# Columns and x of four far panels in one 2.5 MB transfer, in a normalised adjacency product on eight cores

**Profiler page.** How to read it: one execution, slowest core, us unless ns; L and a number is a source line. 1 busy time by engine, 2 the same in 40 slices (tenths; PEclk the granted TensorE clock), 3 DMA queues, 4 the chain that set the end, 5 groups by cost and what they waited for, 6 DMA issues and landing times.

```text
span 829.3 us, 3153 instructions; the slowest of 8 cores (825.8 to 829.3 us)
## 1 busy us (share of the span) xinstructions
PE 358.1 (43%) x612; PEld 155.0 (19%) x612; DVE 283.2 (34%) x195; ACT 256.2 (31%) x307; POOL 192.9 (23%) x136
## 2 busy tenths in 40 slices
PE   0205343354434352524325353536253433359875
PEld 0102111111111111202112111112121111124354
DVE  0244233333333333323333333333232333334354
ACT  0033232333333332323333333333232333353344
POOL 0894212121212112121212121221212121230001
PEclk9956658665677677775766677666776586869998
DMA  8999999999999999999999999999999999999992
GB/s 263 335 342 345 344 339 344 344 349 342 345 348 337 345 348 341 346 345 343 344 341 345 343 350 341 345 340 349 340 352 342 343 341 343 347 343 347 347 335 108
DMA packets 25940, 278.48 MB, mean 336 GB/s; under 512 B 2880, under 2 KB 3008, under 8 KB 11328
## 3 DMA queue, kind: packets, MB, share of 16 engines
q1 hardware_dynamic: 25488, 277.49, 97.4%
q10 hardware_dynamic: 432, 0.79, 0.4%
HBM read 277.22 MB, written 1.05 MB: 336 GB/s over the span
## 4 chain that ended last, share of the span: by engine, by line
DMA 87%; DVE 8%; SPq 3%; PE 1%; issue 1%; POOLq 0%; ACT 0%; POOL 0%; DVEq 0%; ACTq 0%
DMA row_ring<-rows 87%; DVE sums L350 7%; SPq L206 2%; PE ps L470 1%; SPq L219 1%; POOLq L90 0%; POOL rstd L280 0%; SPq L211 0%; DVEq L349 0%; ACT res L329 0%; SPq L218 0%; DVE stats L386 0%; ACT tail_y L304 0%; ACT row_ring L294 0%; DVE mean_var L388 0%
## 5 line engine op out<-in xcount | busy, mean ns | idle before, releaser
L423 PE MATMUL ps<-col_ring 128*128 128x512 f32 x424 | 300.9, 876 | 429.3 <-ACT col_ring L304 429.3
L350 DVE TENSOR_REDUCE sums<-row_ring 128x1 f32<-128x2048 f32 (+2 forms) x115 | 256.5, 2230 | 498.3 <-DMA row_ring<-rows 498.1
L294 ACT ACTIVATE row_ring<-row_ring 128x2048 f32<-128x2048 f32 (+2 forms) x115 | 214.5, 1865 | 512.4 <-DMA row_ring<-rows 512.2
L245 POOL TENSOR_TENSOR col_sum<-col_sum,col_ring 128x1024 f32<-128x1024 f32 x56 | 131.0, 2339 | 521.6 <-DMA col_ring<-far_colx 462.9
L423 PEld LDWEIGHTS ps<-col_ring 128*128 128x128 f32 x424 | 117.8, 292 | 611.3 <-issue 611.3
L249 POOL TENSOR_TENSOR dis<-deg,minus_half 128x1 f32<-128x1 f32 x56 | 32.8, 586 | 82.6 <-DVE deg L356 82.6
L304 ACT ACTIVATE col_ring<-col_ring,dis 128x256 f32<-128x256 f32 x53 | 26.1, 492 | 5.2 <-POOL dis L249 5.2
L423 PE MATMUL ps<-own 128*128 128x512 f32 x64 | 27.6, 592 | 0.0
L294 ACT ACTIVATION_READ_ACCUMULATOR row_ring<-row_ring 128x1 f32 x115 | 21.4, 186 | 0.0
L433 PE MATMUL ps<-wt_sb,xt_sb 128*128 128x256 f32 x12 | 5.3, 636 | 31.2 <-DVE wt_sb L341 31.2
L294 ACT ACT_TABLE_LOAD x1 | 1.3, 1283 | 46.8 <-DMA row_ring<-rows 46.8
(11 more groups left out here) (37 smaller groups left out, 47.8 us busy)
## 6 DMA issues: line engine op xcount, KB each, us to landing
row_ring<-rows SPq DMA_DIRECT2D x111, 2048.0 KB, 25.8
col_ring<-far_colx SPq DMA_DIRECT2D x53, 640.0 KB, 27.7
own<-own_colx SPq DMA_DIRECT2D x2, 2560.0 KB, 17.5
col_ring<-far_colx SPq DMA_DIRECT2D x3, 512.0 KB, 27.2
row_ring<-rows SPq DMA_DIRECT2D x1, 1024.0 KB, 18.0
out<-res SPq DMA_DIRECT2D x4, 256.0 KB, 2.4
row_ring<-rows SPq DMA_DIRECT2D x1, 512.0 KB, 13.0
row_ring<-rows SPq DMA_DIRECT2D x2, 256.0 KB, 5.0
```

Source lines behind the costliest of these rows:

```text
L245: pool.tensor_tensor(col_sum[:, :], col_sum[:, :], col(j), ALU.add).then_inc(col_sum_done, 1)
L294: act.activation(part, part, ACT.Copy, accum_out=sums[:, j, 1 + 2 * c:2 + 2 * c])\
L350: dve.tensor_reduce(sums[:, j, 2 + 2 * c:3 + 2 * c], row_ring[:, n % SLOTS, width // 2:width], AX_X, ALU.add).then_inc(dve_summed, 1)
L423: ins = pe.matmul(h_ps(h, i), x[:, h * P:(h + 1) * P], columns[:, i * BANK:(i + 1) * BANK], start=first, stop=last)
```

**Starting point.**

- time before, median of 3: 830.15 us (829.0 to 830.2)
- profiled execution, own time: 830.89 us
- its span, slowest core: 829.3 us (cores 825.8 to 829.3)
- busy PE / DVE / ACT / POOL: 358.1 / 283.2 / 256.2 / 192.9 us
- DMA: 278.48 MB, mean 336 GB/s; main queue 97.4% of 16 engines' span
- packets: 25940; 11328 of them under 8 KB

**Task.**

```python
# x: [8192, 256], adj: [8192, 8192], W: [256, 256], b: [256], all float32
deg = adj.sum(axis=1)
dis = (deg + 1e-08) ** (-0.5)
a_norm = dis[:, None] * adj * dis[None, :]
h = a_norm @ x
y = x + h @ W.T + b
out = (y - mean(y)) / sqrt(var(y) + 1e-05)      # over the last axis
```

**Patch.** The columns and the x of four panels lie together in memory: for each of 128 partitions first four runs of columns, then four of x, 20 KB in all. One transfer brings them into one of three slots of a column ring of the same total size as before (12 x 5 KB = 3 x 20 KB a partition). Group g is issued behind the rows of panel 4g - 5, and its slot is free when the four panels of group g - 3 have been multiplied and added to the column sum. GpSimd now adds the columns five panels ahead of the degree that it raises, in place of eight, and two a step near the end.

```diff
--- before.py
+++ after.py
@@ -48,7 +48,9 @@
 LAST_WIDTHS = (CHUNK, CHUNK // 2, CHUNK // 4, CHUNK // 8, CHUNK // 8)
 SLOTS = 4
 LEAD = 8
-COL_SLOTS = LEAD + 4
+TOGETHER = 4
+COL_SLOTS = LEAD // TOGETHER + 1
+GROUP_COLS = TOGETHER * OWN_ROWS
 COLX = OWN_ROWS + D
 OWN_LOADS = 2
 TAIL = 3
@@ -70,6 +72,11 @@
             for c, (start, width) in enumerate(zip(starts, widths))]
 
 
+def columns_added_by(j):
+
+    return min(j + 6, FAR - TOGETHER) if j < FAR - LEAD - 1 else min(FAR - TOGETHER + 2 * (j - FAR + LEAD + 2), FAR)
+
+
 def chunks_until(j):
 
     return chunks_of(j)[-1][0] + 1
@@ -80,7 +87,7 @@
 
     rows = nc.dram_tensor("rows", [FAR, P, N], F32, kind="ExternalInput").ap()
     own_colx = nc.dram_tensor("own_colx", [OWN_LOADS, P, OWN // OWN_LOADS, COLX], F32, kind="ExternalInput").ap()
-    far_colx = nc.dram_tensor("far_colx", [FAR, P, COLX], F32, kind="ExternalInput").ap()
+    far_colx = nc.dram_tensor("far_colx", [FAR // TOGETHER, P, TOGETHER * COLX], F32, kind="ExternalInput").ap()
     tail_xt = nc.dram_tensor("tail_xt", [P, TAIL, HALVES, P], F32, kind="ExternalInput").ap()
     w_t = nc.dram_tensor("w_t", [P, HALVES, D], F32, kind="ExternalInput").ap()
     bias = nc.dram_tensor("bias", [P, D], F32, kind="ExternalInput").ap()
@@ -95,7 +102,7 @@
             return ctx.enter_context(nc.semaphore(name))
 
         row_ring = sb("row_ring", [P, SLOTS, CHUNK])
-        col_ring = sb("col_ring", [P, COL_SLOTS, COLX])
+        col_ring = sb("col_ring", [P, COL_SLOTS, TOGETHER * COLX])
         own = sb("own", [P, OWN, COLX])
         col_sum = sb("col_sum", [P, OWN_ROWS])
         h_t = sb("h_t", [P, HALVES, OWN_ROWS])
@@ -178,10 +185,12 @@
         CONSTS_IN, CONSTS_MADE = 16 * 3, 6
 
         def col(j):
-            return col_ring[:, j % COL_SLOTS, 0:OWN_ROWS]
+            first = j % TOGETHER * OWN_ROWS
+            return col_ring[:, j // TOGETHER % COL_SLOTS, first:first + OWN_ROWS]
 
         def x_of(j):
-            return col_ring[:, j % COL_SLOTS, OWN_ROWS:COLX]
+            first = GROUP_COLS + j % TOGETHER * D
+            return col_ring[:, j // TOGETHER % COL_SLOTS, first:first + D]
 
         def own_x(t):
             return own[:, t, OWN_ROWS:COLX]
@@ -191,26 +200,27 @@
             return rows_in[n % SLOTS], 16 * (n // SLOTS + 1)
 
         def col_landed(j):
-            return cols_in[j % COL_SLOTS], 16 * (j // COL_SLOTS + 1)
+            return cols_in[j // TOGETHER % COL_SLOTS], 16 * (j // TOGETHER // COL_SLOTS + 1)
 
         block = ctx.enter_context(nc.Block())
 
 
         @block.sync
         def _(sp):
-            def load_col(j):
-                if j >= COL_SLOTS:
-                    sp.wait_ge(col_used, j - COL_SLOTS + 1)
-                    sp.wait_ge(col_sum_done, OWN + j - COL_SLOTS)
-                width = COLX if j < MAIN else OWN_ROWS
-                sp.dma_start(col_ring[:, j % COL_SLOTS, 0:width], far_colx[j, :, 0:width])\
-                    .then_inc(cols_in[j % COL_SLOTS], 16)
+            def load_cols(g):
+                if g >= COL_SLOTS:
+                    reused = (g - COL_SLOTS + 1) * TOGETHER
+                    sp.wait_ge(col_used, reused)
+                    sp.wait_ge(col_sum_done, OWN - 1 + reused)
+                width = GROUP_COLS + D * min(TOGETHER, MAIN - g * TOGETHER)
+                sp.dma_start(col_ring[:, g % COL_SLOTS, 0:width], far_colx[g, :, 0:width])\
+                    .then_inc(cols_in[g % COL_SLOTS], 16)
 
             for i in range(OWN_LOADS):
                 per = OWN // OWN_LOADS
                 sp.dma_start(own[:, i * per:(i + 1) * per, :], own_colx[i, :, :, :]).then_inc(own_in[i], 16)
-            for j in range(LEAD):
-                load_col(j)
+            for g in range(LEAD // TOGETHER):
+                load_cols(g)
             for j in range(FAR):
                 for n, half, columns in chunks_of(j):
                     if n >= SLOTS:
@@ -218,8 +228,8 @@
                         sp.wait_ge(dve_summed, n - SLOTS + 1)
                     sp.dma_start(row_ring[:, n % SLOTS, 0:columns.stop - columns.start], rows[j, :, half * CHUNK + columns.start:half * CHUNK + columns.stop])\
                         .then_inc(rows_in[n % SLOTS], 16)
-                if j + LEAD < FAR:
-                    load_col(j + LEAD)
+                if (j + 5) % TOGETHER == 0 and LEAD <= j + 5 < FAR:
+                    load_cols((j + 5) // TOGETHER)
             for g, (first, last) in enumerate(BATCHES):
                 sp.wait_ge(act_normalised, sum(len(panels) for panels in ACT_NORMS[:g + 1]))
                 sp.wait_ge(dve_normalised, g + 1)
@@ -260,11 +270,11 @@
             pool.wait_ge(consts_in, CONSTS_IN)
             pool.tensor_tensor(res[:, :, :], own[:, :, OWN_ROWS:COLX],
                                bias_sb[:, None, :].to_broadcast([P, OWN, D]), ALU.add).then_inc(residual_done, 1)
-            for j in range(LEAD):
+            for j in range(columns_added_by(-1)):
                 add_column(j)
             for j in range(FAR):
-                if j + LEAD < FAR:
-                    add_column(j + LEAD)
+                for k in range(columns_added_by(j - 1), columns_added_by(j)):
+                    add_column(k)
                 power(j)
                 if j == FAR - LEAD:
                     pool.wait_ge(own_deg_done, 1)
@@ -495,7 +505,9 @@
             "rows": np.ascontiguousarray(far_rows),
             "own_colx": np.ascontiguousarray(
                 colx[own].reshape(OWN_LOADS, OWN // OWN_LOADS, P, COLX).transpose(0, 2, 1, 3)),
-            "far_colx": np.ascontiguousarray(colx[far]),
+            "far_colx": np.concatenate(
+                [part[far].reshape(FAR // TOGETHER, TOGETHER, P, -1).transpose(0, 2, 1, 3)
+                 .reshape(FAR // TOGETHER, P, -1) for part in (columns, x_panels)], axis=2),
             "tail_xt": np.ascontiguousarray(x_panels[far[MAIN:]].reshape(TAIL, P, HALVES, P).transpose(3, 0, 2, 1)),
             "w_t": w_t,
             "bias": bias,
```

**After the run.** New time over old: 0.9984, so close to no change.

| | before | after |
|---|---|---|
| time, median of 21 runs each | 830.27 us (829.0 to 831.76) | 829.12 us (827.38 to 831.78) |
| ratio, 95% interval | | 0.9984 (0.9977 to 0.9990) |
| spans of the 8 cores | 825.8 to 829.3 us | 824.7 to 826.8 us |
| packets of the slowest core | 25940 | 19891 |

The kernel is faster by 1.15 us on the medians, 0.8 to 1.9 us by the interval. The two profiled executions took 830.89 and 828.37 us. An execution can fall in a slower state, which the ratios leave out; of all that follows only the kernel with four issues for each column load did so, in four of its six executions and its trace.

What follows compares the result with a forecast made beforehand. The prediction took the kernel to be bound by its DMA stream, with bytes unchanged. Larger column packets take 1.3 us off 830.15, the new GpSimd waits are hidden and add nothing: 828.8 us, range 826.0 to 831.8.

Steps and rivals of the forecast that it cites:

- The end moves only with the rate of the stream: DMA stream of row transfers, 87% of the chain: the end moves only if the same bytes change rate or the queue runs dry.
- What the packets are worth: Stretch with columns mixed in, 650 us: larger column packets save at most 3.8 us, 1.9 at half, zero if noise; 1.3 taken.
- the bound: Windows with columns, 344 GB/s, against rows alone, 346: the 0.6% gap over 650 us gives at most 3.8 us.
- the step down from 1.9 to 1.3: Column packets' gain: 1.9 us weighed against zero, should the gap be only noise, giving 1.3 us off 830.15.
- 42 issues fewer: Column loads: 42 of 56 issues removed, named together with three quarters of the column packets; no size of its own.
- GpSimd's new wait is hidden: GpSimd's column adds at a group's landing: scale ready at T+10.6 us, ScalarE asks at T+15 at least, so no cost.
- The way to slower: Column groups: 20 KB packets might move at the first 40 us' 299 GB/s, costing 13.8 us, 844 us; slower had chance 0.14.

**Why the prediction was right: fewer packets in a stream that two cores share.**

The main cause: the kernel reads 277 MB through DMA engines whose busy share is 1.00 in the windows from 60 us on, and 5,376 packets fewer, with the same bytes, let the stream run 0.22% faster (343.6 to 344.4 GB/s over 60 to 710 us, mean of the cores). That made 1.15 us of 830. On a chip where the kernel before takes 835.5 us the kernel after took 832.84 us, 2.7 us less (ratio 0.9969, 0.9960 to 0.9978); with the four-panel transfers kept but cut into 5 KB packets again it took 835.73 us there, as the kernel before (1.0001, 0.9989 to 1.0013).

Point by point:

- *The end moves only with the rate of the stream.* Right. The row transfers are 87% of the chain before and 89% after, and kernels with smaller packets had a lower rate while columns were in the mix: 336 GB/s and 20.2 us more with columns in 1 KB packets, 338 to 339 GB/s and 6.5 us more with columns in 2.5 KB packets (on another chip, where the rate of the kernel before was not traced).
- *What the packets are worth: at most 3.8 us, half of it 1.9, taken as 1.3.* Right in size: 1.15 us, and 2.7 us in the other comparison, both under the bound. That the packets would get half of the bound, and the step down from 1.9 to 1.3, rested on no row, so it is partly luck that 1.3 came so near to 1.15. The bound came from one core's windows, 344 with columns against 346 without; over all cores that gap is 1 to 4 GB/s, so the bound was less firm than it read. The packet records would have given a firmer term: 8 to 9 ns of fixed time for each of 5,376 packets, over 16 engines, 2.7 to 3.0 us.
- *42 issues fewer were named in one breath with the packets.* They had no part that can be seen: with 41 issues fewer but 5 KB packets the ratio was 1.0001 on the chip where the kernel before takes 835.5 us, and 0.9993 (0.9984 to 1.0001) where it takes 830.8 us, with up to 1.3 us still inside the interval.
- *GpSimd's new wait is hidden.* The forecast counted from T, the landing of the last row chunk ahead of a group: the group at T+7.7 us, the scale ready at T+10.6, wanted at T+15 or later. Right: the group was there at T+8.1, the power done at T+10.9, the scale taken at T+16.0. GpSimd's waits for columns fell from 462.9 to 200.4 us and changed nothing, as the kernel with four-panel transfers in 5 KB packets has 206.9 us and the time of before.
- *The way to slower: 20 KB packets move worse, 844 us.* It fell. Past 60 us a 20 KB packet takes 950 ns, 47.5 ns a KB, against 49.5 for one of 5 KB in the kernel before. The low rate of the first 40 us is not theirs either: it is 303.8 GB/s before and 303.9 after on the mean of the cores, though 20 KB packets carry 5.2 MB in the start before and 10.5 MB after.

Why so little: in the comparison of the result only 1.15 of the 2.7 to 3.0 us arrived. An engine's fixed time is not all that fills the stream. Packets take about a quarter longer than their floors (16 KB: 611 ns floor, 757 mean), and in a kernel whose cores ended far apart, a core whose neighbour had finished read the same 16 KB packets at 416 GB/s in place of 348. So the two cores of a pair wait for something they share. The traces fit with time saved on one packet being in part waited out in another: columns and other loads saved 4.4 us per engine, while each row packet took 3.5 ns more, 3.1 us, and on the chip of the other comparison it was 3.1 us saved and 2.5 us taken back. That the sharing is the reason for this is argued from these numbers and was not tried by itself. The Trainium skill, page "DMA: Bandwidth & Descriptors", section "Why small descriptors are slow (HBM only)", names, for small descriptors, a fixed overhead for each packet inside the engine; the floors here, 37.6 ns a KB plus 8 to 9 ns, agree in kind.

What a packet more or less was worth, by time x 16 engines / packets:

| | packets | us | ns a packet |
|---|---|---|---|
| columns 5 to 20 KB, kernel before at 830.3 us | -5,376 | -1.15 | 3.4 |
| columns 5 to 20 KB, kernel before at 835.5 us | -5,376 | -2.7 | 8.0 |
| rows 16 to 8 KB | +14,208 | +11.1 | 12.5 |
| columns 5 to 2.5 KB | +7,168 | +6.5 | 14.5 |
| columns 5 to 1 KB | +28,288 | +20.2 | 11.4 |

Cutting packets cost more than the engine's fixed time, joining them gave that time or less; the steps are between different sizes, and none is another's exact reverse. Open: what makes cutting dearer. With 8 KB rows the packets themselves account for most of it (772 ns for two of 8 KB against 761 for one of 16 KB, about 10 of 11.1 us); with 1 KB columns they took 9.1 us more per engine, and 11 us more passed without a packet on an engine. That the number of entries in the queue is the reason was not tried. Nor was another rival: each kernel that joined or cut packets also laid the same data out anew in memory, so the order of the addresses changed with the packet size, and no run has the one without the other. Also open is why the gain differs between the two comparisons; their intervals just meet (0.9977 to 0.9990 and 0.9960 to 0.9978), so part of the difference can be scatter.

**What to carry to other kernels.**

Where the DMA share is 1.00 and the compute engines wait for it, as here, the bytes set the time, and packet size is a second-order term to be priced from the packet counts: joining packets gave 3 to 8 ns x packets removed / 16 engines, 0.1 to 0.3%, and cutting them cost 11 to 15 ns each. Longer runs were worth the change of layout, as it cost nothing elsewhere; grouping transfers without longer runs gave nothing. A limit that two cores share shows where their ends lie apart: look at the one that is left.

**What the hardware showed that I had not expected.**

- Halving 16 KB row packets cost 1.4% of the time, though two of 8 KB took 772 ns where one of 16 KB took 761: at 16 KB, packet size still matters here.
- Column loads over 32 partitions at a time, four for one, took 13% more time with the same data packets, and the packets of other loads took longer as well (16 KB from 757 to 822 ns, in an execution of 955.8 us).
- 56 issues more, with the same data packets, cost 4.9 us, 0.09 us each, while 41 fewer gave nothing.
- A core whose neighbour had finished read 416 GB/s, beside it 348.
- The kernel before took 830 to 831 us in two comparisons and 835 us in two others; a gain of 1 us can only be seen beside runs of the kernel before on the same chip.
